# One decoder layer on one core: the second phase's entry reordered (first input split before the keys' evictions, values stored from ScalarE's queue, late weights loaded later)

## The chip, the cores and the metric

One NeuronCore of a Trainium2 chip runs the whole program in one launch. The metric is device time in microseconds, median over the runs. Matmuls run on TensorE (PE), evictions and elementwise work on VectorE (DVE), ScalarE (ACT) and GpSimd (POOL); SyncE (SP) computes nothing here and issues nearly all the DMAs.

## The reference, cut to what matters

The input is 2 sequences of 2048 rows of 512 numbers. A state-space mixer with its residual comes first, then cross attention over 77 context rows, then a quantised feed-forward network, a layer norm after each:

```python
x = layernorm(x + attn(x))                       # mixer: the first phase of the kernel
qh, kh, vh = heads(x @ Wq), heads(ctx @ Wk), heads(ctx @ Wv)   # 16 heads of 64
out = softmax(qh @ kh.T / 8) @ vh                # per head, over 77 context rows
x = layernorm(x + out @ Wo + bo)
h = layernorm(x) * g1 + n1
h = bitlinear(h, w1) + b1                        # rounded to 8 bits, weights -1, 0, 1
h = layernorm(gelu(h)) * g2 + n2
x = layernorm(x + bitlinear(h, w2) + b2)
```

## The kernel before, in words

The kernel has two phases. The first (`mixer`) makes the rows after the mixer and stores them in DRAM as `x1`; it also leaves in SBUF the products of the context with Wk and Wv (tile `late`), Wq (in `wide`), and in DRAM the whole-number weights w1 and w2. The second phase (`attention_ffn`, line 1363 on) is what the change touches.

**Folding.** Instead of making queries, the second phase multiplies Wq into the keys once for each sequence b, giving `kf`, so that scores are one product of the input rows with `kf`; and Wo into the values, giving `vw`. A product to be kept exactly is kept as two f16 halves: ScalarE evicts the high half (`fold_keys_high`, L1778; `fold_values_high`, L1787), VectorE then makes the low half (`fold_keys_low`, L1931; `fold_values_low`, L1939). Folding the keys of a sequence takes 12 groups of matmuls (L1647) in PSUM banks 3 to 6, folding the values 10 (L1660 to L1666). The semaphores fold_full, fold_hi and fold_lo count the groups of both. PE may be four groups ahead of VectorE. There is room for one sequence's `vw`: that of sequence 1 is made first (turn 0), stored to DRAM (`values_out`, L1520) and read back when row tile 16 comes; that of sequence 0 is then made in its place (turn 1), and `fold_values_high(0)` waits for the store.

**Turns.** The 4096 rows go in 32 tiles x of 128 rows. Each engine runs its own fixed list in a loop over turns m = -2 to 40; one turn does a different step for each of several tiles (`scores(m)`, `exponentials(m - 1)`, `output_product(m - 2)`, `first_product(m - 3)` and so on). The engines meet through semaphores only, so within an engine the order written in its list is the order of its work, and an instruction that waits holds up all that stands behind it. The same holds for SP's list of DMAs.

**The path of one tile.** SP loads the rows (`load`, L1489, issued in turn x - 1, with four buffers); ScalarE makes the high half in `xt` (`x_high`, L1794, in turn x - 2), VectorE the low half (`x_low`, L1964, in turn x - 1); SP issues a DMA that transposes both into `xT` (`turn_x`, L1496); PE makes the scores in three groups (L1682 to L1684), the first in turn x - 1, the two others in turn x. VectorE takes maxima (L1972) and subtracts them (L1980), ScalarE takes the exponential (L1800), VectorE sums and inverts (L1988, L1995), GpSimd divides (L1591), ScalarE copies the part over column 128 of each pair (`p_rest`, L1809), PE transposes in three groups (`turn_p`, L1726; evicted by `p_high` L1823 and `p_low` L2002) and multiplies by `vw` (`output_product`, L1742 to L1744). After the two norms and the gain g1 and bias n1 the rows are rounded (L1843, L1850) and `turn_hq` (L1503) transposes them by DMA; `first_product` (L1697) with w1 needs that transposed tile; `hidden` (L2102) adds b1. `hidden_gain` and `hidden_bias` on GpSimd use g2 and n2; `second_product` (L1710) uses w2.

**Late weights.** SP's list begins with bo (L1535). In turn -1 it loads Wo (L1524) ahead of the first rows; in turn 0 b2, g1, n1 ahead of tile 1's rows; in turn 1 w1 (over Wq's place), b1, g2, n2 ahead of tile 2's rows; in turn 2 w2 (over Wo's place, after the last folding) ahead of tile 3's rows. A row of 512 or 2048 numbers is written to all 128 partitions, 256 KB or 1 MB. In turn 0 `values_out` stands between `load(1)` and `turn_x(1)`, and waits for VectorE's last low half of the values.

**Entry.** After Wq is transposed (L1635, evicted by L1896 and L2173) ScalarE and VectorE evict the keys of sequence 0 before their loops begin, so ahead of `x_high(0)` and `x_low(0)`.

Of the kernel before, what the change touches and what calls it, by code (L numbers as in the profile page):

```python
# [13 lines left out]
P = 128  # L14
# [3 lines left out]
KD = DM // P  # L18
# [1339 lines left out]
ROWS = 10  # L1358
KFOLDS = KD * 3
# [3 lines left out]
def attention_ffn(nc, x1_d, vw_d, wo_d, w12_d, wide, late, k127, ident, bo_d, g1_d, n1_d, b1_d, g2_d, n2_d, b2_d, out_d, stored, B, NB):  # L1363
# [5 lines left out]
    with ctx:  # L1369
        def sb(name, shape, dt=F32):  # L1370
# [49 lines left out]
        k1, k2 = spare[:, 40:44], spare[:, 44:48]  # L1420

        S = {n: ctx.enter_context(nc.semaphore("a_" + n)) for n in (
            "held bo_in rows_in const_set wo_in w1_in w2_in wq_T wqT_act wqT_dve fold_full fold_hi fold_lo vw_out vw_in0 vw_in1 "
            "xa_in0 xa_in1 xa_in2 xa_in3 x_hi x_lo xT_in scores maxed reduced p_exp sums inverse p_done p_rest p_T p_hi p_lo wo_full "
            "c_sum c_stat c_mean c_var pw_c c_shift c_norm x2b_set "
            "d_stat d_mean d_var pw_d d_shift d_norm d_gain d_bias d_max d_clip d_inv d_scale d_round hq_set hqT_in "
# [50 lines left out]

        @block.sync
        def _(sp):
            def rows(*pairs):  # L1480
                for dst, src in pairs:
                    sp.dma_start(dst[:, :], src.partition_broadcast(P)).then_inc(S["rows_in"], 16)

            def load(x):
                if not on(x):
                    return
                after(sp, "c_sum", x - 3)
                after(sp, "x_lo", x - 3)
                sp.dma_start(xa[:, x % 4, :], x1_d[x * P:(x + 1) * P, :]).then_inc(S[f"xa_in{x % 4}"], 16)  # L1489

            def turn_x(x):
                if not on(x):
                    return
                sp.wait_ge(S["x_lo"], x + 1)
                after(sp, "scores", x * 3)
                sp.dma_start(xT[:, :, :], xt[:, :, :].rearrange("p s n -> p (s n)"), transpose=True).then_inc(S["xT_in"], 16)  # L1496

            def turn_hq(x):
                if not on(x):
                    return  # L1500
                sp.wait_ge(S["hq_set"], x + 1)
                after(sp, "f1_full", x * 4)
                sp.dma_start(hqT[:, :, :], hq, transpose=True).then_inc(S["hqT_in"], 16)  # L1503

            def turn_h2(x):
                if not on(x):
                    return
                sp.wait_ge(S["h2_set"], x + 1)
                after(sp, "f2_full", x)
                sp.dma_start(h2T[:, :, :], h2q[:, :], transpose=True).then_inc(S["h2T_in"], 16)  # L1510

            def store(x):
                if not on(x):
                    return
                sp.wait_ge(S["f_norm"], x + 1)
                sp.dma_start(out_d[x * P:(x + 1) * P, :], ob[:, x % 2, :]).then_inc(S[f"stored{x % 2}"], 16)

            def values_out():
                sp.wait_ge(S["fold_lo"], KFOLDS + ROWS)
                sp.dma_start(vw_d, vw[:, :, :, :]).then_inc(S["vw_out"], 16)  # L1520

            def late_weights(m):
                if m == -1:
                    sp.dma_start(wo, wo_d.rearrange("(k p) n -> p k n", p=P)).then_inc(S["wo_in"], 16)  # L1524
                elif m == 0:
                    rows((b2, b2_d), (g1, g1_d), (n1, n1_d))
                elif m == 1:
                    sp.wait_ge(S["wq_T"], KI)
                    sp.dma_start(w1q.rearrange("p k n -> p (k n)"), w12_d[0].rearrange("p i n -> p (i n)")).then_inc(S["w1_in"], 16)
                    rows((b1, b1_d), (g2, g2_d), (n2, n2_d))  # L1530
                elif m == 2:
                    sp.wait_ge(S["fold_full"], 2 * KFOLDS + 2 * ROWS)
                    sp.dma_start(w2q.rearrange("p k n -> p (k n)"), w12_d[1].rearrange("p i n -> p (i n)")).then_inc(S["w2_in"], 16)

            sp.dma_start(bo[:, :], bo_d.partition_broadcast(P)).then_inc(S["bo_in"], 16)  # L1535

            for m in turns:
                late_weights(m)
                turn_hq(m - 4)
                load(m + 1)  # L1540
                turn_h2(m - 6)
                store(m - 8)
                if m == 0:
                    values_out()
                turn_x(m + 1)
            for s in range(2):
                sp.wait_ge(S[f"stored{s}"], 16 * NCH // 2)

# [2 lines left out]
        def _(pool):  # L1551
# [50 lines left out]
            def hidden_gain(x):  # L1602
                if not on(x):
                    return
                if x == 0:
                    pool.wait_ge(S["rows_in"], 6 * 16)
                hid = h1[:, x % 2, :]
                pool.wait_ge(S["h_norm"], x + 1)
                pool.tensor_tensor(hid, hid, g2[:, :], ALU.mult).then_inc(S["g2_mul"], 1)  # L1609
# [162 lines left out]
        def _(act):  # L1772
            def fold_keys_high(b, k):

                for gr in range(3):
                    g, made, w, cols = fold_part(b, k, gr)
                    act.wait_ge(S["fold_full"], g + 1)
                    act.activation(kf[:, b, 0, k, cols], made[:, 0:w], ACT.Copy, scale=KSCALE).then_inc(S["fold_hi"], 1)  # L1778

            def fold_values_high(b):  # L1780

                if b == 0:
                    act.wait_ge(S["vw_out"], 16)
                for i in range(ROWS):
                    g, made = value_part(b, i)
                    act.wait_ge(S["fold_full"], g + 1)
                    act.activation(vw[:, 0, i, :], made[:, :], ACT.Copy, scale=KSCALE).then_inc(S["fold_hi"], 1)  # L1787

            def x_high(x):
                if not on(x):  # L1790
                    return
                act.wait_ge(S[f"xa_in{x % 4}"], 16 * (x // 4 + 1))
                after(act, "xT_in", 16 * x)
                act.activation(xt[:, 0, :], xa[:, x % 4, :], ACT.Copy).then_inc(S["x_hi"], 1)  # L1794
# [7 lines left out]
            def p_rest(x):  # L1802
                if not on(x):
                    return
                if x == 0:
                    act.wait_ge(S["const_set"], 4)
                act.wait_ge(S["p_done"], x + 1)
                after(act, "p_T", x * 3)
                act.activation(rest[:, :].rearrange("p (j m) -> p j m", j=PAIRS)[:, :, 0:PW - P],  # L1809
                               probs(x).rearrange("p (j m) -> p j m", j=PAIRS)[:, :, P:PW], ACT.Copy).then_inc(S["p_rest"], 1)  # L1810
# [83 lines left out]
            for j in range(0, KI, 2):  # L1894
                act.wait_ge(S["wq_T"], j + 1)
                act.activation(wqT[:, j, :], bank[j][:, :], ACT.Copy).then_inc(S["wqT_act"], 1)  # L1896
            for k in range(KD):
                fold_keys_high(0, k)
            for m in turns:
                exponentials(m - 1)  # L1900
                gelu(m - 4)
                d_normed(m - 3)
                squares(m - 4)
                hidden_norm(m - 4)
                d_round(m - 3)
                d_whole(m - 3)
                hidden_round(m - 5)
                p_rest(m - 1)
                if m == 1:
                    for k in range(KD):  # L1910
                        fold_keys_high(1, k)
                    fold_values_high(0)
                p_high(m - 1, 0)
                hidden_whole(m - 5)
                p_high(m - 1, 1)
                c_normed(m - 2)
                if m == 0:
                    fold_values_high(1)
                x_high(m + 2)
                f_normed(m - 7)  # L1920
                p_high(m - 1, 2)

# [2 lines left out]
        def _(dve):  # L1925
# [167 lines left out]
            def hidden(x, gr):  # L2093
                if not on(x):
                    return
                if gr == 0:
                    if x == 0:
                        dve.wait_ge(S["rows_in"], 6 * 16)
                    dve.wait_ge(S["d_inv"], x * 2 + 2)
                    after(dve, "h2_set", x - 1)  # L2100
                dve.wait_ge(S["f1_full"], x * 4 + gr + 1)
                dve.scalar_tensor_tensor(out=h1[:, x % 2, gr * 512:(gr + 1) * 512], in0=bank[5 + gr % 2][:, :], scalar=k1[:, x % 4:x % 4 + 1],  # L2102
                                         in1=b1[:, gr * 512:(gr + 1) * 512], op0=ALU.mult, op1=ALU.add).then_inc(S["h1_set"], 1)
# [67 lines left out]
            for j in range(1, KI, 2):  # L2171
                dve.wait_ge(S["wq_T"], j + 1)
                dve.tensor_copy(wqT[:, j, :], bank[j][:, :]).then_inc(S["wqT_dve"], 1)  # L2173
            for k in range(KD):
                fold_keys_low(0, k)
            for m in turns:
                hidden(m - 4, 1)
                p_low(m - 2, 1)
# [12 lines left out]
                d_gain(m - 3)  # L2191
                f_shift(m - 7)
                x_low(m + 1)
                d_bias(m - 3)
                e_var(m - 4)
                exp_inverse(m - 1)
# [83 lines left out]
```

## Time and profile before

Median of 3 runs 2537.2 us (2537.01 to 2540.58). The profiled execution took 2536.97 us, its span is 2535.2 us.

| stretch of the span | us | PE busy | DVE busy | ACT busy | POOL busy | granted PE clock |
|---|---|---|---|---|---|---|
| first phase, 0 to 1709.6 | 1709.6 | 1677.94 | 1447.04 | 1211.88 | 528.31 | 1.00 |
| change of phase, to 1716.2 | 6.6 | 0.00 | 2.26 | 0.00 | 0.55 | 0.65 |
| entry of the second phase, to 1853 | 136.8 | 107.76 | 72.98 | 53.10 | 16.79 | 0.88 |
| rest, to 2535.2 | 682.2 | 622.74 | 555.78 | 578.97 | 453.41 | 0.98 |

Each line is one stretch; busy times are microseconds of each engine in it, and the clock is the share of TensorE's full speed (2.4 GHz) that was granted. In a row of the timeline further down the first number is the start, the second the time from the first start to the last end of the instructions merged in it; a bracket gives the idle time of that engine just before and what ended it. `SPq` rows are SP's issues of DMAs. "Late", `wide` and `a_...` are the program's names of tiles; `a_b` stands for the rows b1 and b2, `a_g` and `a_n` for gains and biases, `a_w` for the tile that holds first Wo and then w2, `wide<-w_whole` for w1, `wide<-x` for a tile of input rows, `a_x` for x2 and `a_h` for h1.

### The profile page before, as it was taken

To read this page: it belongs to the slowest core of one execution; us is meant where nothing else is said; L and a number is where in the kernel's file an instruction comes from. 1 tells how busy PE (TensorE), PEld (TensorE's weight loads), DVE (VectorE), ACT (ScalarE), POOL (GpSimd) and SP (SyncE) were. 2 spreads that over 40 slices of the span, in tenths; PEclk is the share of its full clock that TensorE was granted. 3 is DMA by queue.
4 is the path that set the end of the run, shared out by engine and by line. 5 is a ranking of instruction groups with operands and counts; after the bars stand their busy time and mean duration, and the time that the engine had idled before them with its cause. 6 is when DMAs were issued, how large, how long until landed. Compare 5 with 4: busy or idle time off the path is not lost. (4 is left out here: it accounts for less than half of the span.)

```text
span 2535.2 us, 42700 instructions
## 1 busy us (share of the span) xinstructions
PE 2408.4 (95%) x14774; PEld 1385.9 (55%) x14774; DVE 2078.1 (82%) x3979; ACT 1844.0 (73%) x2868; POOL 999.1 (39%) x1209
## 2 busy tenths in 40 slices
PE   7999999999999999999999999986799999999984
PEld 4556566566566656655656656654445444454431
DVE  7999788788889988988878888853688888888874
ACT  7877587587578768758757657732388888888884
POOL 1222233233333323324323333410166666666674
PEclk9999999999999999999999999997999999999997
DMA  6564342343243344434233214215223333333322
GB/s 188 163 206 143 125 146 94 132 154 130 77 143 133 102 151 150 150 125 141 76 118 128 106 56 173 88 50 184 76 49 66 67 66 107 67 69 68 67 46 61
DMA packets 211736, 281.50 MB, mean 111 GB/s; under 512 B 127680, under 2 KB 153408, under 8 KB 202560
## 3 DMA queue, kind: packets, MB, share of 16 engines
q1 hardware_dynamic: 210976, 276.14, 34.7%
q8 instruction: 118, 1.93, 0.3%
q10 hardware_dynamic: 544, 2.62, 0.3%
q14 instruction: 98, 0.80, 0.1%
HBM read 212.66 MB, written 36.70 MB: 98 GB/s over the span
## 5 line engine op out<-in xcount | busy, mean ns | idle before, releaser
L982 DVE SCALAR_TENSOR_TENSOR m_xbc<-m_raw,m_cw,m_xbc 128x512 f32<-128x512 f32 x960 | 810.6, 845 | 145.5 <-ACT m_xbc L753 122.5
L212 PE MATMUL m_pj<-m_xs,wide 128*128 128x512 f16 x1536 | 583.8, 380 | 0.8 <-ACT m_xbc L753 0.8
L213 PE MATMUL m_pj<-m_xs,wide 128*128 128x512 f16 x1536 | 583.1, 380 | 0.0
L214 PE MATMUL m_pj<-m_xs,wide 128*128 128x512 f16 x1536 | 583.1, 380 | 0.0
L410 POOL COPY m_tails<-m_raw 128x3 f32<-128x3 f32 x320 | 90.6, 283 | 748.4 <-ACT m_xbc L753 748.0
L752 ACT ACTIVATE m_raw<-m_pj 128x512 f32<-128x512 f32 x320 | 189.1, 591 | 190.7 <-PE m_pj L214 190.3
L758 ACT ACTIVATE m_xbc<-m_xbc 128x512 f32<-128x512 f32 x320 | 201.0, 628 | 75.9 <-DVE m_xbc L982 74.9
L214 PEld LDWEIGHTS m_pj<-m_xs,wide 128*128 128x128 f16 x1536 | 150.5, 98 | 182.0 <-issue 1.4
L753 ACT ACTIVATE m_xbc<-m_pj,m_cb,m_cw 128x512 f32<-128x512 f32 x320 | 246.9, 771 | 0.0
L212 PEld LDWEIGHTS m_pj<-m_xs,wide 128*128 128x128 f16 x1536 | 153.6, 100 | 160.7 <-issue 8.5
L213 PEld LDWEIGHTS m_pj<-m_xs,wide 128*128 128x128 f16 x1536 | 150.5, 98 | 152.6 <-issue 1.1
L786 ACT ACTIVATE m_dec<-m_cumB,m_ncum 128x128 f32<-128x128 f32 x512 | 162.1, 390 | 0.7
L1560 POOL TENSOR_TENSOR late<-late,a_half 128x1 f32<-128x1 f32 x128 | 69.4, 550 | 230.7 <-DVE late L2116 162.2
L1609 POOL TENSOR_TENSOR a_h<-a_h,a_g 128x2048 f32<-128x2048 f32 x32 | 145.6, 4548 | 14.4 <-ACT a_h L1872 14.4
L1697 PE MATMUL a_bank<-wide,a_hqT 128*128 128x512 bf16 x512 | 131.5, 385 | 16.1 <-DMA a_hqT<-late 13.8
L1682 PE MATMUL a_bank<-a_kf,a_xT 128*128 128x462 f16 (+1 forms) x384 | 131.0, 341 | 16.0 <-DMA a_xT<-a_xt 16.0
L1710 PE MATMUL a_bank<-a_w,a_h2T 128*128 128x512 bf16 x512 | 119.0, 387 | 27.9 <-DMA a_h2T<-a_h2q 27.8
L1616 POOL TENSOR_TENSOR a_h<-a_h,a_n 128x2048 f32<-128x2048 f32 x32 | 145.2, 4538 | 0.2
L438 POOL TENSOR_TENSOR m_sqsum<-m_sqsum,m_sq 128x512 f32<-128x512 f32 x56 | 72.1, 1288 | 169.7 <-ACT m_sq L772 169.7
L763 ACT ACTIVATE m_zb<-m_pj 128x512 f32<-128x512 f32 x64 | 37.8, 591 | 128.4 <-PE m_pj L214 128.4
L1742 PE MATMUL a_bank<-a_vw,a_PT 128*128 128x512 f16 x320 | 121.9, 381 | 9.5 <-DVE late L2150 8.7
L431 POOL TENSOR_TENSOR m_ybuf<-m_xD,m_yi 128x512 f32<-128x512 f32 x64 | 103.6, 1618 | 69.5 <-DVE m_yhl L1128 56.8
(240 smaller groups left out, 5459.6 us busy)
## 6 DMA issues: line engine op xcount, KB each, us to landing
wide<-parts SPq DMA_DIRECT2D x56, 1536.0 KB, 8.1
m_cumB<-cums SPq DMA_DIRECT2D x64, 512.0 KB, 3.8
m_ecB<-ecums SPq DMA_DIRECT2D x128, 128.0 KB, 3.0
parts<-wide SPq DMA_DIRECT2D x8, 1536.0 KB, 7.8
m_xin<-in_x SPq DMA_DIRECT2D x8, 1024.0 KB, 11.0
m_xr<-in_x SPq DMA_DIRECT2D x8, 1024.0 KB, 7.2
late<-in_w1T SPq DMA_DIRECT2D x16, 512.0 KB, 5.4
x<-m_xr SPq DMA_DIRECT2D x32, 256.0 KB, 2.0
```

The lines of the kernel that those rows point to most:

```text
L212: eng.matmul(out, ahi(k), bhi(k), start=(k == 0), stop=False)
L213: eng.matmul(out, ahi(k), blo(k), start=False, stop=False)
L214: mm = eng.matmul(out, alo(k), bhi(k), start=False, stop=(k == n - 1))
L752: act.activation(raw[t % 2][:, CONV - 1:CONV - 1 + T], pj[t % 2][:, :], ACT.Copy, scale=1 / WSCALE)
L753: act.activation(xbc[n % 2][:, t * T:(t + 1) * T], pj[t % 2][:, :], ACT.Identity, scale=cw3[:, ch:ch + 1], bias=cb[:, ch:ch + 1]).then_inc ...
L758: act.activation(xbc[n % 2][:, t * T:(t + 1) * T], xbc[n % 2][:, t * T:(t + 1) * T], ACT.Silu).then_inc(S["silu"], 1)
L786: ins = act.activation(dec[:, h, c * P:(c + 1) * P], cumB[:, h, c * P:(c + 1) * P], ACT.Exp, bias=column("ncum", it, h, c))
L982: dve.scalar_tensor_tensor(out=acc, in0=raw[t % 2][:, k:k + T], scalar=cw[:, ch:ch + 1, k], in1=acc, op0=ALU.mult, op1=ALU.add).then_inc(S ...
L1609: pool.tensor_tensor(hid, hid, g2[:, :], ALU.mult).then_inc(S["g2_mul"], 1)
L1616: pool.tensor_tensor(hid, hid, n2[:, :], ALU.add).then_inc(S["n2_add"], 1)
L1682: pe.matmul(bank[gr][:, 0:w], xT[:, k, :], kf[:, b, 0, k, cols], start=(k == 0), stop=False)
L1697: mm = pe.matmul(bank[5 + gr % 2][:, :], hqT[:, k, :], w1q[:, k, gr * 512:(gr + 1) * 512], start=(k == 0), stop=(k == KD - 1))
```

## The change

In the second phase, on four engines' lists; no arithmetic changes. ScalarE evicts the keys of sequence 0 after `x_high(0)` (in turn -2), VectorE after `x_low(0)` (in turn -1). `p_rest(0)` moves behind the evictions of turn 1. The store of the values' product is issued by ScalarE after its evictions of sequence 1's values, where it waits for the last low half. On SP, bo moves from the head to behind Wo, and every late weight moves behind that turn's `load` and `turn_x`. Rows g1, n1, b2 now come in turn 1 ahead of w1, b1 in turn 2, and g2, n2 and w2 in turn 3. b1 and the pair g2, n2 get semaphores of their own.

```diff
@@ SP
-            def values_out():
-                sp.wait_ge(S["fold_lo"], KFOLDS + ROWS)
-                sp.dma_start(vw_d, vw[:, :, :, :]).then_inc(S["vw_out"], 16)
-
             def late_weights(m):
                 if m == -1:
                     sp.dma_start(wo, wo_d.rearrange("(k p) n -> p k n", p=P)).then_inc(S["wo_in"], 16)
-                elif m == 0:
-                    rows((b2, b2_d), (g1, g1_d), (n1, n1_d))
+                    sp.dma_start(bo[:, :], bo_d.partition_broadcast(P)).then_inc(S["bo_in"], 16)
                 elif m == 1:
+                    rows("rows_in", (g1, g1_d), (n1, n1_d), (b2, b2_d))
                     sp.wait_ge(S["wq_T"], KI)
                     sp.dma_start(w1q.rearrange("p k n -> p (k n)"), w12_d[0].rearrange("p i n -> p (i n)")).then_inc(S["w1_in"], 16)
-                    rows((b1, b1_d), (g2, g2_d), (n2, n2_d))
                 elif m == 2:
+                    rows("b1_in", (b1, b1_d))
+                elif m == 3:
+                    rows("late_in", (g2, g2_d), (n2, n2_d))
                     sp.wait_ge(S["fold_full"], 2 * KFOLDS + 2 * ROWS)
                     sp.dma_start(w2q.rearrange("p k n -> p (k n)"), w12_d[1].rearrange("p i n -> p (i n)")).then_inc(S["w2_in"], 16)
 
-            sp.dma_start(bo[:, :], bo_d.partition_broadcast(P)).then_inc(S["bo_in"], 16)
-
             for m in turns:
-                late_weights(m)
                 turn_hq(m - 4)
                 load(m + 1)
                 turn_h2(m - 6)
                 store(m - 8)
-                if m == 0:
-                    values_out()
                 turn_x(m + 1)
+                late_weights(m)
@@ ScalarE, fold_values_high
+                if b == 1:
+                    act.wait_ge(S["fold_lo"], KFOLDS + ROWS)
+                    act.dma_start(vw_d, vw[:, :, :, :]).then_inc(S["vw_out"], 16)
@@ ScalarE, its list
-            for k in range(KD):
-                fold_keys_high(0, k)
             for m in turns:
...
                 hidden_round(m - 5)
-                p_rest(m - 1)
                 if m == 1:
                     for k in range(KD):
                         fold_keys_high(1, k)
                     fold_values_high(0)
+                p_rest(m - 1)
...
                 x_high(m + 2)
+                if m == -2:
+                    for k in range(KD):
+                        fold_keys_high(0, k)
@@ VectorE, its list
-            for k in range(KD):
-                fold_keys_low(0, k)
             for m in turns:
...
                 x_low(m + 1)
+                if m == -1:
+                    for k in range(KD):
+                        fold_keys_low(0, k)
```

## Rows read from the trace of the kernel before

**Rows 1.** SP's DMA issues in the timeline: start us, us of issuing, operation.

```profile
1732.82 1.35 SPq L1496 DMA_TRANSPOSE a_xT<-a_xt  x1
...
1754.88 0.33 SPq L1520 DMA_DIRECT2D vw_parts<-a_vw  x1
1755.33 4.36 SPq L1496 DMA_TRANSPOSE a_xT<-a_xt  x1
1759.73 1.36 SPq L1529 DMA_DIRECT2D wide<-w_whole  x1
...
1763.90 0.60 SPq L1489 DMA_DIRECT2D wide<-x  x1
...
1829.84 1.23 SPq L1496 DMA_TRANSPOSE a_xT<-a_xt  x1
```

**Rows 2.** PE in the timeline: start us, us, instructions, idle before and its end.

```profile
1736.04 0.56 PE L1682 MATMUL a_bank<-a_kf,a_xT 128*128 128x462 f16 x1 [4.98 <-DMA a_xT<-a_xt]
...
1764.51 0.57 PE L1682 MATMUL a_bank<-a_kf,a_xT 128*128 128x462 f16 x1 [11.04 <-DMA a_xT<-a_xt]
...
1786.96 7.32 PE L1647 MATMUL a_bank<-late,a_h 128*128 128x154 f32 x42 [10.61 <-DVE a_kf L1931]
...
1813.78 0.39 PE L1742 MATMUL a_bank<-a_vw,a_PT 128*128 128x512 f16 x1 [0.89 <-DVE a_PT L2002]
...
1836.86 1.03 PE L1697 MATMUL a_bank<-wide,a_hqT 128*128 128x512 bf16 x4
```

**Rows 3.** ScalarE in the timeline, same columns.

```profile
1722.26 0.60 ACT L1896 ACTIVATE a_h<-a_bank 128x512 f32<-128x512 f32 x1 [0.90 <-PE a_bank L1635]
...
1731.43 0.62 ACT L1794 ACTIVATE a_xt<-wide 128x512 f16<-128x512 f32 x1
...
1779.55 1.21 ACT L1800 ACTIVATE a_pr<-a_pr 128x1232 f32<-128x1232 f32 x1
...
1832.93 0.63 ACT L1850 ACTIVATE late<-a_hx 128x512 bf16<-128x512 f32 x1
```

**Rows 4.** VectorE in the timeline, same columns.

```profile
1730.38 1.81 DVE L1931 SCALAR_TENSOR_TENSOR a_kf<-a_bank,a_kf 128x462 f16<-128x462 f32 x3 [0.29 <-ACT a_kf L1778]
...
1755.31 0.63 DVE L1980 TENSOR_TENSOR a_pr<-a_bank,a_hm 128x462 f32<-128x462 f32 x1
...
1769.35 0.64 DVE L1972 TENSOR_REDUCE a_hm<-a_bank 128x6 f32<-128x462 f32 x1 [12.47 <-PE a_bank L1684]
...
1786.27 2.12 DVE L1931 SCALAR_TENSOR_TENSOR a_kf<-a_bank,a_kf 128x462 f16<-128x462 f32 x4 [1.86 <-ACT a_kf L1778]
```

**Rows 5.** DMA issues of 1716 to 1717 us: operation, KB, us to landing.

```profile
a_w<-in_Wo SPq DMA_DIRECT2D x1, 2048.0 KB, 10.3
a_bo<-in_bo SPq DMA_DIRECT2D x1, 256.0 KB, 4.8
```

**Rows 6.** DMA issues of 1754 to 1758 us, same columns.

```profile
vw_parts<-a_vw SPq DMA_DIRECT2D x1, 2560.0 KB, 8.1
a_xT<-a_xt SPq DMA_TRANSPOSE x1, 9.1
```

**Rows 7.** DMA issues of 1759 to 1800 us, same columns.

```profile
wide<-w_whole SPq DMA_DIRECT2D x1, 2048.0 KB, 11.2
...
a_n<-in_ln_b SPq DMA_DIRECT2D x1, 1024.0 KB, 15.2
wide<-x SPq DMA_DIRECT2D x1, 256.0 KB, 15.1
```

**Rows 8.** Stretches: from:to, length; busy us of each engine; granted clock, DMA.

```profile
1736.00:1739.00 3.00, 2.96 (x8) 1.19 (x9) 0.00 (x0) 0.00 (x0) 0.00 (x0) 0.51 0.93 227
1764.50:1769.50 5.00, 5.00 (x14) 1.95 (x15) 0.15 (x1) 0.00 (x0) 0.00 (x0) 0.50 1.00 415
...
2139.00:2142.00 3.00, 1.78 (x9) 0.84 (x10) 1.67 (x5) 2.99 (x4) 0.03 (x1) 1.00 0.44 132
```

**Rows 9.** PE in the timeline of turn 16's neighbourhood.

```profile
2140.22 3.63 PE L1710 MATMUL a_bank<-a_w,a_h2T 128*128 128x512 bf16 x16 [3.09 <-DMA a_h2T<-a_h2q]
```

More of the change, by code:

```diff
@@ L1422, in attention_ffn @@
         S = {n: ctx.enter_context(nc.semaphore("a_" + n)) for n in (
-            "held bo_in rows_in const_set wo_in w1_in w2_in wq_T wqT_act wqT_dve fold_full fold_hi fold_lo vw_out vw_in0 vw_in1 "
+            "held bo_in rows_in b1_in late_in const_set wo_in w1_in w2_in wq_T wqT_act wqT_dve fold_full fold_hi fold_lo vw_out vw_in0 vw_in1 "
             "xa_in0 xa_in1 xa_in2 xa_in3 x_hi x_lo xT_in scores maxed reduced p_exp sums inverse p_done p_rest p_T p_hi p_lo wo_full "
@@ L1479, in _, with rows @@
         def _(sp):
-            def rows(*pairs):
+            def rows(name, *pairs):
                 for dst, src in pairs:
-                    sp.dma_start(dst[:, :], src.partition_broadcast(P)).then_inc(S["rows_in"], 16)
+                    sp.dma_start(dst[:, :], src.partition_broadcast(P)).then_inc(S[name], 16)
             def load(x):
@@ L1605, in hidden_gain @@
                 if x == 0:
-                    pool.wait_ge(S["rows_in"], 6 * 16)
+                    pool.wait_ge(S["late_in"], 2 * 16)
                 hid = h1[:, x % 2, :]
@@ L2097, in hidden @@
                     if x == 0:
-                        dve.wait_ge(S["rows_in"], 6 * 16)
+                        dve.wait_ge(S["b1_in"], 16)
                     dve.wait_ge(S["d_inv"], x * 2 + 2)
```

## The prediction, made before the changed kernel ran

> **What bounds the kernel now.** I read the stretches first: the first phase and the rest of the second keep PE busy 98% and 91% of the time, while the entry, 136.8 us, has 29 us without a matmul. The page's chain of waits says the same: DMA and issue have shares there that they have nowhere else. The change touches the entry alone, so the question is how many microseconds earlier the loop of turns gets going, and what the moved loads take back. Next, PE's gaps in the entry [rows 2]: 4.98 us before the first scores (waiting for the transposed tile 0), 11.04 before tile 1's scores (tile 1's transposition), 10.61 within the second folding of keys (VectorE's evictions), 0.89 before the first output product. Then SP's list [rows 1] against DMA landings [rows 5 to 7], to see why. Tile 1's transposition is issued at 1755.33, right behind the values' store, and lands 9.1 us later because the store's 2560 KB go first (8.1) [rows 6]. Then w1, b1, g2, n2 (5 MB) are issued, and tile 2's rows behind them at 1763.90 need 15.1 us [rows 1, 7]: they land at 1779.0. ScalarE, whose list has x_high(2) ahead of exponentials(0), starts that exponential only at 1779.55 [rows 3], although VectorE's last subtraction for it, the operation after the maximum of 1769.35 [rows 4], is over at about 1770.4. All of turn 1, the second folding included, hangs on that.
>
> **The change part by part**, in the times of the profiled execution.
>
> *The head.* Tile 0's rows are now the first DMA; ScalarE evicts its last Wq bank until 1722.86 and then spends 0.62 on x_high(0) [rows 3], where it now idles until 1723.49. x_low(0) runs to 1724.3, its transposition lands at about 1727.5 (3.1 us), long before the keys are ready. VectorE starts the keys' low halves some 0.2 us later but has gaps of 0.29 between them; they still end at about 1732.2 (1730.38 + 1.81) [rows 4]. So tile 0's scores start at 1732.25 instead of 1736.04: 3.8 us. PE then has idled 1.2 us instead of 4.98. After 4.98 us of idling its clock was 0.51 for 3 us; after 3.09 us of idling elsewhere it was 1.00 [rows 8, 9]. I take full speed: half of 3.0, 1.5 us more. Scores(0) end at 1738.4 instead of 1743.7, gain 5.3.
>
> *Wo and bo.* Wo is issued at 1725.6 behind that transposition. It landed 10.3 us after issue with bo ahead of it [rows 5], so now at about 1736.0, bo and tile 1's rows by 1737.5. Folding the values needs both at 1738.4: hidden, by 1 to 2 us only. If Wo took the longest landing of such a load, 15.2 [rows 7], everything would move 3 us.
>
> *Tile 1 and the store.* PE folds the values for 9.75 us, to 1748.15. Tile 1's rows land by 1737.5, x_low(1) ends by 1739.4, and its transposition, no longer behind the store, has landed at 1742.6. So scores(1, 0) wait only for VectorE's subtraction, which was over 2.5 us after PE's last folding (1755.31 + 0.63 against 1764.51 - 11.04) [rows 2, 4]: they start at 1750.7, gain 13.8. From their first matmul to the maximum it took 4.84 us (1764.51 to 1769.35) at clock 0.50 [rows 2, 4, 8]; after 2.5 us of idling I take full clock, 2.5 us, gain 2.3. ScalarE waits some 1.4 us for VectorE, issues the store (0.33 on SP [rows 1]) at 1749.6, then does x_high(2); queued behind is exponentials(0), not due before 1754.4. That wait is free; without this cover it would cost 2.
>
> The Trainium skill, Trainium Kernel Development and Optimization, section Key Constraints, speaks against this part: DMAs from all queues run on the same engines, so another queue saves only the time of issuing, which would be 0.33 here. The trace shows that what SP pays is the wait in front of the issue, with tile 1 ready at 1742 and behind it; the sum goes by that.
>
> *Tile 2's rows* are issued at 1740.9, behind nothing large, and land by 1744. So the exponential starts when VectorE has subtracted, 1754.4, against 1779.55 [rows 3]: 25.2 us.
>
> *Second folding.* PE enters it after scores(1) at 1756.9 (36 products in 6.2 us at full clock). VectorE is ready at 1759.5 (exponential 1.2, sums 1.4, split of tile 2 0.6, inverse, two maxima and a subtraction) instead of 1786.27 [rows 4], for the evictions no longer stand behind p_rest(0) and through it behind GpSimd's 2.26 us of division. PE, four banks ahead, is just not stopped: 64 matmuls of 0.134 end at 1765.5 instead of 1794.28 (1786.96 + 7.32) [rows 2]. Gain 28.8. Store read-back is no issue: the store lands by 1758, the place is needed at 1767. Folding the values and the turn of p(0) keep their lengths; p_rest(0), 0.4 us behind the last eviction, lies beside p's first transposition.
>
> *Tile 3's rows* stand behind w1 and three small rows issued at about 1759, landing by 1771, needed at 1781. So PE's 0.89 us before the first output product [rows 2] goes too: gain 29.6 there, to be kept by everything behind.
>
> *What is taken back.* In turn 3, g2, n2 and w2 (4 MB) go out right behind tile 4's transposition, 1829.84 + 1.23 [rows 1], and ahead of turn_hq(0), whose rows are ready at 1833.56 (1832.93 + 0.63) [rows 3]. I go on in the old times here, since up to there PE is back to back from 1813.78. Three landings show that SP's DMAs land in order: tile 1's transposition 1.4 us behind the store [rows 6], tile 2's rows right behind n2 [rows 7], both far longer than alone. Rate: from w1's landing (1759.73 + 11.2 = 1770.9) to tile 2's rows (1779.0) 3.25 MB took 8.1 us, 2.5 per MB [rows 1, 7]. Tile 4's transposition is over at 1832.9; 4 MB are 10.0, and 1.5 pass to the landing as from tile 1's transposition (1764.4) to w1's (1770.9, 5.0 of it data). w2 lands at 1844.4, the transposed hq at 1845.2 to 1845.8. PE wanted it at 1836.86 [rows 2]: a stall of 8.3 to 8.9, taken as 8.3; bounds 5.7 (no delay behind tile 4's transposition) and 10 (the whole 5.25 MB in 19.25 us). Nothing absorbs it: PE's list, VectorE's hidden(0, 0) and with it exponentials(3) stand behind. Tile 5's rows land 0.7 later, before ScalarE wants them. After such a gap the clock is half for 5 us [rows 8]; PE loses 2.5, the ScalarE chain that follows (exponential, GELU) about 1.5. Taken: 1.5.
>
> The Trainium skill, DMA: Bandwidth & Descriptors, section Where 436 GB/s comes from, has HBM's share for a core, about 358 GB/s, bind such loads; an estimate by it is 11.7 us for these 4 MB and a time 1.7 us longer. The trace disagrees, moving 415 GB/s in one stretch [rows 8].
>
> **Sum.** 29.6 - 8.3 - 1.5 = 19.8. The profiled execution took 2536.97, the median is 2537.2: 2517.2 us.
>
> **Rivals.**
> (a) No stall in turn 3: the transposed hq doesn't queue behind the weights. For it: each transposition uses the ring for little. Against: [rows 6] show one doing just that. Time: 2537.0 - 29.6 = 2507.4.
> (b) The opening gives less: tile 0's rows land as late as before (some 1727.6, then behind bo and Wo), ScalarE waits 4.7 us with all keys' evictions behind it, and Wo, issued later still, adds to it. For it: Wo has little margin. Against: nothing is ahead of tile 0's rows now. 4.7 to 8 us lost: 2522 to 2525; with the clock low at both gaps as well, 3.8 more, 2529.
> (c) The other side: the stall is larger than the gain. A row spread over all partitions may be slow: bo's 256 KB took 4.8 us [rows 5]. If g2 and n2 scale by that, they take 38.4 us, w2 5.0 behind them; hq lands at 1832.9 + 38.4 + 5.0 + 2.9 = 1879.2, the stall is 42.3, the sum 29.6 - 42.3 - 1.5 = -14.2: 2551. It decides from 12 us per row on (stall 28.1). Against: n2 and its like took about 2.5 us each once flowing [rows 7].
> (d) It doesn't do what it says: tile 2's rows remain late because SP stands in turn_x(1). It would need tile 1's rows to land after 1765; weighed within (b).
>
> **Chances.** Forecast 0.80; (a) 0.10; (b), (d) 0.07; (c) 0.03. The forecast's own bounds: 29.6 - 5.7 - 0 = 23.9 gives 2513; Wo 2 late, one gap at low clock 1.5, stall 10, clock 2.5 gives 29.6 - 16.0 = 13.6, 2523.4. Reaching a little to both sides: 2510 to 2525.5. A measurement tells 0.2% (5.1 us) from no change: faster 0.94, within 0.02, slower 0.04; only (c) and a worse (b) are not faster.
>
> **What would show it.** Right: scores(0) at about 1732 and scores(1, 0) at about 1751 without waiting for a DMA; exponentials(0) at about 1754; the second folding uninterrupted, over at about 1765; the first output product at about 1784; then one gap of some 8 us before the first L1697, ended by the transposed hq. Wrong: a gap at L1660 (Wo or bo late), at the first x_high, at fold_values_high(0) (store late), no gap or one above 10 us at L1697, or gaps in turns 4 to 6 that are not there now.

## The result, and the profile after

The changed kernel takes 2521.28 us (median of 4 runs, 2517.88 to 2522.94) against 2538.89 us for the kernel before on the same chips; the ratio is 0.9926, interval 0.9914 to 0.9937. Its profiled execution took 2520.72 us, 16.25 less than the one that the prediction counted from, where 19.8 had been forecast; the median fell by 17.6.

The page of the changed kernel, its first two parts in extract: no engine does less work, the span is shorter.

```profile
span 2519.0 us, 42700 instructions
...
PE 2407.0 (96%) x14774; PEld 1384.8 (55%) x14774; DVE 2077.6 (82%) x3979; ACT 1844.5 (73%) x2868; POOL 998.0 (40%) x1209
```

SP's issues after, from the timeline (start, us of issuing), to be laid beside [rows 1]:

```profile
1716.64 0.32 SPq L1489 DMA_DIRECT2D wide<-x  x1
1724.77 1.35 SPq L1496 DMA_TRANSPOSE a_xT<-a_xt  x1
1726.18 0.56 SPq L1520 DMA_DIRECT2D a_w<-in_Wo  x1
...
1739.82 1.44 SPq L1496 DMA_TRANSPOSE a_xT<-a_xt  x1
1741.33 0.55 SPq L1489 DMA_DIRECT2D wide<-x  x1
...
1802.23 0.57 SPq L1482 DMA_DIRECT2D a_g<-in_ln_g  x1
1802.85 0.43 SPq L1482 DMA_DIRECT2D a_n<-in_ln_b  x1
1803.33 0.43 SPq L1531 DMA_DIRECT2D a_w<-w_whole  x1
1804.69 1.23 SPq L1503 DMA_TRANSPOSE a_hqT<-late  x1
...
1833.48 1.19 SPq L1503 DMA_TRANSPOSE a_hqT<-late  x1
```

Tile 0's transposition goes out 8 us earlier (1724.77 for 1732.82), tile 1's 15.5 us earlier, and tile 2's rows at 1741.33 instead of 1763.90. The rows from 1802.23 to 1804.69 are the debt: 4 MB, and the first transposed hq behind them.

PE after, from the timeline; a bracket is the idle time before and what ended it. It is to be laid beside [rows 2]:

```profile
1732.98 0.36 PE L1676 MATMUL a_bank<-a_kf,a_xT 128*128 128x462 f16 x1 [1.27 <-DVE a_kf L1929]
...
1751.60 0.35 PE L1676 MATMUL a_bank<-a_kf,a_xT 128*128 128x462 f16 x1 [2.63 <-DVE a_pr L1978]
...
1757.86 8.59 PE L1641 MATMUL a_bank<-late,a_h 128*128 128x154 f32 x64
...
1815.75 1.86 PE L1691 MATMUL a_bank<-wide,a_hqT 128*128 128x512 bf16 x4 [7.62 <-DMA a_hqT<-late]
```

The waits of 4.98 and 11.04 us for transposed tiles have become 1.27 and 2.63 us for VectorE; the second folding, broken by 10.61 us before, is one run of 64 matmuls; and a new gap of 7.62 us stands before the first L1691. ScalarE's first exponential starts 24.4 us earlier than before (1779.55 in [rows 3]):

```profile
1755.19 1.23 ACT L1797 ACTIVATE a_pr<-a_pr 128x1232 f32<-128x1232 f32 x1 [3.71 <-DVE a_pr L1978]
```

What PE waits for in the new gap, DMA issues with KB and us to landing:

```profile
a_w<-w_whole SPq DMA_DIRECT2D x1, 2048.0 KB, 11.6
a_g<-in_ln_g SPq DMA_DIRECT2D x1, 1024.0 KB, 4.9
a_n<-in_ln_b SPq DMA_DIRECT2D x1, 1024.0 KB, 6.8
a_hqT<-late SPq DMA_TRANSPOSE x1, 10.9
```

g2 lands at 1807.1, n2 at 1809.65 (2.5 later), w2 at 1814.9, the transposed hq, 10.9 us after its issue, at 1815.6. The last number of this stretch is what the DMA engines moved, in GB/s:

```profile
1806.00:1810.00 4.00, 2.13 (x11) 0.88 (x9) 2.68 (x7) 0.42 (x1) 0.55 (x1) 1.00 1.04 428
```

The Trainium skill, DMA: Bandwidth & Descriptors, section Where 436 GB/s comes from, sets about 358 GB/s for a core's share of HBM. Only one core runs this program, and for it the measurement decides: 428 GB/s.

Where the time went shows in the times at which SP issues turn_hq(x). In the kernel before, the first two were:

```profile
1833.59 1.19 SPq L1503 DMA_TRANSPOSE a_hqT<-late  x1
...
1852.16 1.19 SPq L1503 DMA_TRANSPOSE a_hqT<-late  x1
```

Before minus after is 28.9 us for x = 0 (1833.59 - 1804.69), 18.7 for x = 1 to 11, 18.3 for 12 to 14, 16.5 for 15 to 26, about 16.2 for 27 to 31. So three things: a gain of 28.9, a loss of 10.2 in turn 3, and a second loss of 1.8 near the values' read-back, beside two small steps of 0.5 and 0.4.

### The profile page after: what moved, and what is told of

The parts are those of the page before. It is cut to its first block and busy times, and to the rows that moved or that the text cites. A ratio compares the mean times of both kernels' runs of the same rounds, so it can differ in the third digit from the quotient of the medians.

```text
span 2519.0 us, 42700 instructions
## 1 busy us (share of the span) xinstructions
PE 2407.0 (96%) x14774; PEld 1384.8 (55%) x14774; DVE 2077.6 (82%) x3979; ACT 1844.5 (73%) x2868; POOL 998.0 (40%) x1209
## 5 line engine op out<-in xcount | busy, mean ns | idle before, releaser
L1691 PE MATMUL a_bank<-wide,a_hqT 128*128 128x512 bf16 x512 | 133.9, 390 | 24.1 <-DMA a_hqT<-late 22.1
```

Source lines behind the costliest of these rows:

```text
L1691: mm = pe.matmul(bank[5 + gr % 2][:, :], hqT[:, k, :], w1q[:, k, gr * 512:(gr + 1) * 512], start=(k == 0), stop=(k == KD - 1))
```

## The experiments

**Method.** The executions of one kernel differ by some microseconds, and the kernels ran on different chips, on which the kernel before took 2537.5 to 2540.7 us; each ratio is against the kernel before on the same chip. A difference of one to three microseconds between two medians below therefore says little. So each kernel is also read by two distances in its profile. The first, the entry, is from the end of the transposition of Wq, where the keys' folding starts, to PE's first transposition of p(0), the whole way through the entry: 82.7 us before (1805.35 - 1722.66), 54.2 after (1777.52 - 1723.30). The second is the loss of turn 3: what the difference of turn_hq's issue against the kernel before drops by from x = 0 to x = 1. Both come from one profiled execution of each kernel.

| kernel | median us | ratio to before | entry | loss of turn 3 |
|---|---|---|---|---|
| changed | 2521.28 | 0.9926 | 54.2 | 10.2 |
| all_gap | 2509.92 | 0.9882 | 55.9 | 0.0 |
| all_gap_again | 2509.13 | 0.9883 | 54.2 | 0.0 |
| w2_gap | 2512.32 | 0.9893 | 55.9 | 3.0 |
| rows_gap | 2515.06 | 0.9902 | 55.9 | 4.6 |
| store_sp | 2531.22 | 0.9966 | 64.1 | 10.0 |
| keys_first | 2524.52 | 0.9941 | 60.8 | 8.9 |
| prest | 2521.66 | 0.9929 | 57.4 | 9.9 |
| store_act_alone | 2526.02 | 0.9952 | 73.7 | 0.0 |
| weights_alone | 2537.29 | 0.9994 | 73.2 | 10.0 |
| fill_hq | 2525.70 | 0.9951 | 54.2 | 13.7 |

**1. all_gap: the 5 MB in the stretch in which SP's queue is idle.**

```diff
-                elif m == 2:
-                    rows("b1_in", (b1, b1_d))
-                elif m == 3:
-                    rows("late_in", (g2, g2_d), (n2, n2_d))
-                    ...
+            def between(m):
+                if m == 2:
+                    rows("b1_in", (b1, b1_d))
+                    rows("late_in", (g2, g2_d), (n2, n2_d))
+                    sp.wait_ge(S["fold_full"], 2 * KFOLDS + 2 * ROWS)
+                    sp.dma_start(w2q...)
...
                 store(m - 8)
+                between(m)
                 turn_x(m + 1)
```

> The changed kernel with b1, g2, n2 and w2 (5 MB) issued in turn 2 between the rows' load and the transposition, a stretch in which SP's queue was idle for 24 us, instead of b1 in turn 2 and the 4 MB in turn 3 behind the transposition. Theory (the gap of 7.6 us before the first L1697 is the 4 MB in front of the transposed hq, and the clock then costs 2.6 more): the transposed hq lands 2.4 us after its issue, no gap, PE's clock stays full, the time falls by 10.2 us to about 2511, 28 us under the kernel before. Rival (the gap belongs to the first hq itself or to w1, not to bytes in front): gap and time stay, 2521.

SP's timeline of this kernel (start, us of issuing):

```profile
1761.76 0.43 SPq L1489 DMA_DIRECT2D wide<-x  x1
1762.23 1.22 SPq L1482 DMA_DIRECT2D a_b<-in_b  x1
1763.49 0.85 SPq L1482 DMA_DIRECT2D a_g<-in_ln_g  x1
1764.38 0.67 SPq L1482 DMA_DIRECT2D a_n<-in_ln_b  x1
1776.36 0.33 SPq L1532 DMA_DIRECT2D a_w<-w_whole  x1
1785.83 1.23 SPq L1496 DMA_TRANSPOSE a_xT<-a_xt  x1
```

And who PE waited for from 1780 to 1850 (us, times, longest):

```profile
PE a_bank L1693 <- DMA a_hqT<-late: 1.3, 2, 0.9
```

n2 lands at 1780.8 (16.4 us after its issue), w2 at 1785.7 (9.3), and the next transposition goes out at 1785.83. The 7.6 us are gone, and so is all of turn 3's loss: 11.4 us in the median (11.2 by the ratios) for the 10.2 expected. Measured again: 2509.13, expected as

> The kernel with b1, g2, n2 and w2 in turn 2 between load and transposition once more, on the same chip as the kernels with fills: 2509 to 2511 if the first measurement holds; in its profile the clock may stay or fall at the two gaps of 2.6 and 3 us, each fall costing 1.6 to 1.7.

**2. w2_gap and rows_gap: half of the bytes.** One leaves g2 and n2 in turn 3, the other w2; the other 2 MB go into turn 2 ahead of the transposition, and b1 stays behind it.

```diff
 # w2_gap                                        # rows_gap
                 elif m == 3:
                     rows("late_in", ...)        # moved to turn 2 in rows_gap
-                    sp.dma_start(w2q...)        # moved to turn 2 in w2_gap
```

> The changed kernel with w2 alone (2 MB) moved from turn 3 into turn 2 between load and transposition; g2 and n2 stay in turn 3. Theory (in order, 2.5 us per MB): gap 7.6 - 5.0 = 2.6 us, too short for the clock to fall, so 7.6 us of the 10.2 come back, about 2513.7. Rival (rows spread over all partitions are the slow part of the 4 MB): the gap stays above 5 us and the clock falls, 2518 or more.

> The changed kernel with g2 and n2 (2 MB, spread over the partitions) moved into turn 2 between load and transposition; w2 stays in turn 3. Theory: same bytes left in front as with w2 moved, so gap 2.6 us and about 2513.7. Rival (rows slow): gap under 1 us, about 2511.5. Rival (w2 slow): gap above 5 us, 2518.

PE's gap in w2_gap, from its timeline:

```profile
1811.51 1.02 PE L1695 MATMUL a_bank<-wide,a_hqT 128*128 128x512 bf16 x4 [2.84 <-DMA a_hqT<-late]
```

and in rows_gap:

```profile
1810.80 1.02 PE L1695 MATMUL a_bank<-wide,a_hqT 128*128 128x512 bf16 x4 [3.23 <-DMA a_hqT<-late]
```

Both within 0.7 us of the 2.6 expected, rows spread over the partitions and w2 alike: it is bytes in front that count. The loss of turn 3 was 3.0 and 4.6, the medians 1.4 us under and over the 2513.7 expected. The 1.4 us by which the second exceeds its gap came with a lower clock, against the expectation that such a gap is too short for that. The 3 us behind the gap in w2_gap and in rows_gap, the granted clock is the third number from the end:

```profile
1811.51:1814.51 3.00, 3.00 (x17) 1.79 (x18) 1.83 (x4) 1.50 (x3) 0.00 (x0) 1.00 0.00 0
```

```profile
1810.80:1813.80 3.00, 3.00 (x12) 1.55 (x13) 1.26 (x3) 1.38 (x3) 0.00 (x0) 0.70 0.00 0
```

**3. store_sp: the values' store back on SP.**

```diff
+                if m == 0:
+                    values_out()
                 turn_x(m + 1)
...
-                if b == 1:
-                    act.wait_ge(S["fold_lo"], KFOLDS + ROWS)
-                    act.dma_start(vw_d, ...)
```

> The changed kernel with the values' store put back on SP between load(1) and the transposition of tile 1, all else as changed. Theory (SP's wait for VectorE and then 2560 KB stand in front of tile 1's transposition): it is issued at about 1751 and lands 9 us later at 1760, scores(1, 0) start 8.5 us later and at half clock, 2.3 more: about 11 us lost, 2532. Rival (another queue saves only the time of issuing): 0.3 us, 2521.5.

PE's timeline:

```profile
1759.02 0.57 PE L1682 MATMUL a_bank<-a_kf,a_xT 128*128 128x462 f16 x1 [11.07 <-DMA a_xT<-a_xt]
...
1786.36 0.63 PE L1726 MATMUL a_bank<-ident,a_pr 128*128 128x128 f32 x4 [1.49 <-issue]
...
1824.60 1.87 PE L1697 MATMUL a_bank<-wide,a_hqT 128*128 128x512 bf16 x4 [7.63 <-DMA a_hqT<-late]
```

The 11 us gap of [rows 2] is back (11.07 for 11.04), and the entry is 9.9 us longer, as is the median, for 11 expected. The Trainium skill, Trainium Kernel Development and Optimization, section Key Constraints, says that issuing from another queue saves only the issue's own time: 0.33 us here. The measured 9.9 are what stands behind the store on SP: tile 1's transposition went out only at 1750.15, when VectorE was done (1739.82 in the changed kernel), and landed 8.8 us later, where tile 4's in the changed kernel, with nothing in front, took 3.0. On ScalarE nothing urgent stands behind the store.

**4. keys_first: the head undone.**

```diff
+            for k in range(KD):
+                fold_keys_high(0, k)      # and fold_keys_low on VectorE
             for m in turns:
...
-                if m == -2:
-                    for k in range(KD):
-                        fold_keys_high(0, k)
```

> The changed kernel with the keys' evictions put back ahead of the loops, so ahead of the first input's split; all else as changed. Theory: tile 0's transposition is issued at about 1732.8 again, scores(0) wait for it until 1736 at half clock (5.3 us), and Wo and bo, now behind that transposition, land at about 1745, 1.3 us after the scores: 6 to 6.6 us lost, about 2527.5. Rival (a later Wo hides the head's gain, or the head was worth nothing): within 1 us of 2521.3.

PE's timeline:

```profile
1735.63 0.57 PE L1676 MATMUL a_bank<-a_kf,a_xT 128*128 128x462 f16 x1 [5.05 <-DMA a_xT<-a_xt]
...
1744.56 1.10 PE L1654 MATMUL a_bank<-a_bo,a_first 128*128 128x512 f32 x2 [1.09 <-DMA a_bo<-in_bo]
...
1757.00 0.36 PE L1676 MATMUL a_bank<-a_kf,a_xT 128*128 128x462 f16 x1 [2.62 <-DVE a_pr L1977]
```

Both mechanisms are there: the wait for tile 0 with the slower clock, and 1.09 us for bo, which comes in behind Wo. The entry is 6.5 us longer (60.75 for 54.22), as expected. The median missed the expectation: it rose by 3.2 only (3.8 by the ratios) for about 6.2. Turn 3 lost 1.3 less here, and the executions of the two kernels don't overlap (2523.05 to 2526.02 against 2517.88 to 2522.94) but come close. Why the median shows little more than half of the entry's loss stays open.

**5. prest: p_rest(0) back ahead of the evictions.**

```diff
                 hidden_round(m - 5)
+                p_rest(m - 1)
                 if m == 1:
                     ...
-                p_rest(m - 1)
```

> The changed kernel with p_rest(0) put back ahead of the second folding's evictions; all else as changed. Theory: the evictions wait for GpSimd's division, over at about 1761, so begin some 2.5 us later; PE is four banks ahead and stops for about 2 us: 2523.3. Rival (PE's lead covers it): no difference, 2521.3. Rival (the clock falls as well): 4 us, 2525.

PE's timeline:

```profile
1761.85 5.78 PE L1641 MATMUL a_bank<-late,a_h 128*128 128x154 f32 x42 [1.27 <-DVE a_kf L1929]
```

PE stops for 1.27 us for 2 expected, and the entry is 1.5 us longer than all_gap's, whose clock ran alike. The median, 2521.66, shows none of it: a gain seen in the trace and too small for these runs.

**6. store_act_alone: only that edit, on the kernel before** (the diff of 3 the other way round, on the old lists).

> The kernel before with one edit: the values' store issued by ScalarE as in the change; head, late weights and p_rest as before. Theory: tile 1's transposition goes out at 1742 and lands at 1745, scores(1, 0) start at 1756 at full clock; w1, b1, g2, n2 go out from 1743.5 on, tile 2's rows behind them land at about 1760 instead of 1779, exponentials(0) follow at about 1761: some 18 us gained with no gap in turn 3, about 2519 to 2522, as much as the whole change. Rival (the gain needs the weights out of the way of tile 2's rows): under 8 us, 2530 or more.

DMA issues of 1743 to 1756 us, KB and us to landing:

```profile
vw_parts<-a_vw ACTq DMA_DIRECT2D x1, 2560.0 KB, 13.1
...
a_g<-in_ln_g SPq DMA_DIRECT2D x1, 1024.0 KB, 12.4
a_n<-in_ln_b SPq DMA_DIRECT2D x1, 1024.0 KB, 20.8
wide<-x SPq DMA_DIRECT2D x1, 256.0 KB, 20.5
```

2526.0, neither theory's number: some 11 us gained instead of 18. The store did leave SP, but it shared the DMA engines with n2: what had taken 2.5 us per MB took 8.9 (from g2's landing at 1757.0 to n2's at 1765.9 for 1 MB), the store 13.1 us instead of 8.1 [rows 6]. Tile 2's rows landed at 1766.6, not 1760, and the second folding still had a gap of 9.25 us, with the clock at 0.50 in the 3 us behind it. A queue of one's own cures the order, not the bandwidth.

**7. weights_alone: only SP's new order, on the kernel before.**

> The kernel before with one edit: the SP list and semaphores of the change (bo behind Wo, late weights behind each turn's transposition, g2, n2, w2 in turn 3), with the store still on SP, the keys' evictions ahead of the loops and p_rest(0) ahead of the second folding. Theory: tile 2's rows land at about 1766 instead of 1779, which is worth 7 to 9 us, Wo's lateness takes 1.3 and the gap in turn 3 with its clock 10.2: nothing or a little slower than before, 2538 to 2542. Rival (moving the weights is the change's gain): 2530 or less.

2537.29 in 10 runs, ratio 0.9994 (0.9985 to 1.0003): no difference, as expected. The entry is 9.5 us shorter (73.2 for 82.7), turn 3 gives back 10.0. The new places of the weights do let tile 2's rows through: PE's gap of 10.61 us in the second folding [rows 2] is 1.12 here.

```profile
1777.61 5.78 PE L1647 MATMUL a_bank<-late,a_h 128*128 128x154 f32 x42 [1.12 <-DVE a_kf L1931]
```

Alone they gain nothing in the end because their debt in turn 3 is as large as what they give.

**8. fill_hq: PE kept busy in the gap of turn 3.** Matmuls of no use, before the wait.

```diff
+                        fill(bank[5], 16)      # pe.matmul(dst, first, bo) 16 times
                     pe.wait_ge(S["hqT_in"], 16 * (x + 1))
```

> The changed kernel with 16 matmuls of no use (128x512 f32, 0.43 us each, 6.9 us in all) in PE's 7.6 us gap before the first L1691, written to a bank that is free then. Theory (2.6 us behind the gap are the clock, fallen during it): the clock stays 1.00, the gap still ends with the transposed hq, and issue to issue the loss of turn 3 falls from 10.2 to some 7.8: 2.4 us faster, about 2519. Rival (the 2.6 us are a chain on ScalarE and VectorE that the gap makes late): no gain, 2521.3 or slightly more.

PE's timeline, then the stretches of the fill and behind it (from:to, length; busy us of PE, weight loads, DVE, ACT, POOL; granted clock; DMA):

```profile
1807.70 13.90 PE L1665 MATMUL a_bank<-a_bo,a_first 128*128 128x512 f32 x32
```

```profile
1807.70:1821.60 13.90, 13.90 (x33) 6.09 (x33) 0.93 (x2) 0.00 (x0) 0.47 (x1) 1.00 0.57 207
1821.60:1826.00 4.40, 4.35 (x24) 2.42 (x24) 3.39 (x7) 3.06 (x5) 0.00 (x0) 1.00 0.00 0
```

I had the price wrong by two: such a matmul takes two passes of 0.43 us, so the fill ran 13.9 us and 6 beyond the transposed hq. As a version it is slower (2525.7). As a measurement it still answers: PE was held for 13.9 us with the clock at 1.00 and turn 3 lost 13.7, while in the changed kernel a gap of 7.6 lost 10.2 and the stretches behind it ran at reduced clock:

```profile
1814.00:1818.00 4.00, 2.25 (x7) 1.25 (x8) 0.24 (x1) 0.00 (x0) 0.00 (x0) 0.50 0.40 93
1818.00:1822.50 4.50, 4.50 (x16) 2.08 (x15) 2.75 (x6) 3.66 (x6) 0.00 (x0) 0.59 0.02 4
```

So the 2.6 us behind the gap are the clock, not a delay that the other engines would have had anyway. They pass it on: in the changed kernel VectorE, between two steps of `hidden` for tile 0, waits for PE's slow groups, where with the fill it goes from one to the next without a wait.

```profile
1820.21 0.75 DVE L2100 SCALAR_TENSOR_TENSOR a_h<-a_bank,late,a_b 128x512 f32<-128x512 f32 x1 [1.19 <-PE a_bank L1691]
1822.12 0.75 DVE L2100 SCALAR_TENSOR_TENSOR a_h<-a_bank,late,a_b 128x512 f32<-128x512 f32 x1 [0.56 <-PE a_bank L1691]
```

**9. gap_fills and short_fills: the same idea on the best version,** before scores(1, 0) and before second_product(12).

> The kernel with b1, g2, n2 and w2 in turn 2 between load and transposition (2509.9 us, 2508.4 to 2510.3) with two fills of such matmuls: 5 before scores(1, 0), where PE waits 2.6 us for VectorE, and 6 before second_product(12), where it waits 3 us for a transposition behind the values' read-back. Theory: in the profiles the clock fell in some executions at each of these gaps and stayed in others, at 1.6 to 1.7 us a time; filled, it never falls: 1.5 to 3 us faster, about 2507.5, with a narrower spread. Rival (the fills delay what waits behind them as much as the clock gives back): 2510 or more.

2511.47 (0.9894), slower than all_gap's 2509.13 on the same chip: each fill was twice as long as meant and outlasted its gap by some 2 us. With fills of the right length:

> The kernel with b1, g2, n2 and w2 in turn 2 between load and transposition, with fills at the two gaps that fit them: the traces show that such a matmul takes two passes, 0.87 us, so 2 of them (1.7 us) before scores(1, 0) and 3 (2.6 us) before second_product(12). Theory (clock): both gaps end as before with the clock at 1.00 in every execution, so what they cost by the clock, 1.7 at each where it fell, is gone: about 2507.5 against 2509.1 and 2509.9, and the profile shows 12 scores in 2.4 us and second_product(12) in 3.6. Rival (the falls are worth nothing in the median): 2509 to 2510.

2508.78 (2507.89 to 2509.93), ratio 0.9883 (0.9866 to 0.9899). In its profile no clock falls at either place (4 passes in 1.98 us, then 0.71 us idle; second_product(12) in 3.63 us), but 0.3 to 1.1 us under all_gap is within what these runs leave open, and the ratios are equal (0.9883 against 0.9882 and 0.9883). Inconclusive as a gain.

The version to keep is all_gap: 11 to 12 us under the changed kernel, 29 to 31 under the kernel before.

## Why the prediction was right, and where it was not

- **The head.** Scores(0) were forecast at 1732.25 and started at 1732.98, in a second phase that itself began 0.44 us later and spent 0.2 more on Wq. The clock stayed full. Experiment 4 gives 6.5 us for it in the entry, Wo included, and 3.2 in the median.
- **Wo and bo.** Hidden as said: bo landed at 1736.8 and PE wanted it at 1739.2. With the head undone it landed at 1744.4 and cost 1.09 us.
- **Tile 1 and the store.** Scores(1, 0) at 1751.60 for 1750.7, waiting for VectorE. The store's place is worth 9.9 us.
- **Tile 2 and the second folding.** Exponentials(0) at 1755.19 for 1754.4; folding unbroken. The gain up to the first hq, forecast 29.6, was 28.9, and 29.5 when counted from the start of the keys' folding, since the folding began 0.6 us later in this execution.
- **The stall.** The transposed hq was forecast at 1845.2 in old times, 1815.6 in new ones; it landed at 1815.6. That it agrees to the tenth is partly luck: the 4 MB were issued 0.7 us later than forecast and took 0.7 less. The gap is 7.6 and not 8.3 mainly because PE arrived 0.9 us later (1808.13 for 1807.26). Mechanism and rate (2.5 us per MB) stand by experiments 1 and 2; rival (a) would have given 2507.4 and needed the hq to pass the weights.
- **The clock behind it, the step that failed.** Taken as 1.5, against 2.5 for PE itself, on the argument that the ScalarE chain sets the pace there. It was 2.6, about PE's own 2.5: VectorE's `hidden` waits for each group of first_product(0), so at half clock the chain behind it slipped as much as PE (experiment 8). The gap being 0.7 too large in the sum and the clock 1.1 too small, the two together were off by only 0.4: 10.2 for 9.8.
- **The read-back, not in the sum at all.** Its gap of some 3 us was there before [rows 9] with the clock at 1.00; in the changed kernel's profile it was 3.23 us and the clock fell: 1.8 us. The sum had taken everything behind turn 3 as unchanged. That the change causes this fall is not shown: all_gap kept its clock there in one profile and lost it in the other. The 3.6 us between 19.8 and 16.25 are, to about 0.2, this 1.8, two steps of 0.5 and 0.4 whose cause stays open, 0.7 missing at the first hq and 0.4 in turn 3.
- **Rival (c)**, slow rows, is refuted by rows_gap: g2 and n2 weigh no more than w2.

## What to carry to other kernels

A load that is not urgent should go where its queue is otherwise idle, and behind whatever the next engine waits for: look at the stretch after it as well as the stretch before, since a queue that serves in order sends the bill to the next small transfer, here 2.5 us for each megabyte. A long store that waits for its data belongs on a queue whose owner has nothing urgent behind it, but it takes its bandwidth along. Count what an edit gives and what it takes back apart. In the entry the parts nearly add up: the store alone 9.0 us, the loads alone 9.5, the head 6.5 and p_rest(0) 1.5, all together 28.5. In the time the store alone gave 11 us, the loads alone nothing because turn 3 took 10.0 back, all together 17.6, and with the debt moved to idle time 29.

## What the runs showed of the hardware

The same short gap of PE doesn't always cost the same. Before scores(1, 0) PE was idle for 2.6 us in nine profiles: in four (changed, keys_first, fill_hq, all_gap_again) the granted clock stayed 1.00, in five (all_gap, w2_gap, rows_gap, prest, store_act_alone) it fell to about 0.7 in the two 3 us stretches behind. Between kernels that are otherwise alike in the entry (all_gap and all_gap_again, which are the same kernel) this made it 1.6 us longer. A clock of 0.50 is 1.2 GHz and 1.00 is 2.4; a value between is a stretch with some of both. The stretches in all_gap:

```profile
1750.20:1753.20 3.00, 2.98 (x11) 1.35 (x12) 0.80 (x2) 0.00 (x0) 0.00 (x0) 0.70 1.03 437
1753.20:1756.20 3.00, 3.00 (x13) 1.28 (x12) 1.03 (x2) 1.20 (x1) 0.00 (x0) 0.74 0.77 328
```

and in the changed kernel:

```profile
1751.60:1754.60 3.00, 3.00 (x16) 1.53 (x17) 1.24 (x3) 0.00 (x0) 0.00 (x0) 1.00 1.03 437
1754.60:1757.60 3.00, 3.00 (x21) 1.77 (x20) 1.70 (x3) 1.23 (x1) 0.00 (x0) 1.00 0.77 328
```

At the values' read-back it was the same: second_product(12) took 3.63 us in the kernel before, and in the changed one

```profile
2122.09 5.30 PE L1704 MATMUL a_bank<-a_w,a_h2T 128*128 128x512 bf16 x16 [3.23 <-DMA a_h2T<-a_h2q]
```

while in weights_alone the clock fell behind a gap that was shorter than the one of before (2.90 for 3.09). The length of the gap alone doesn't decide it: at this place the clock fell behind gaps of 2.90, 3.02, 3.03, 3.05, 3.10, 3.13 and 3.23 us, and stayed behind 2.95, 2.99, 3.08 and 3.09.

Before scores(1, 0) something earlier goes with it. In the four profiles in which the clock stayed, PE's transposition of Wq, its first work after the change of phase and some 30 us before, had taken 6.42 to 6.63 us; in the five in which it fell, 5.04 to 5.98. So what becomes of the clock at this gap was settled, or at least foreshadowed, before the gap; by what, the runs don't show.

Two such places, 1.6 to 1.7 us each, are of the size of the spread between executions of one kernel. That they make it up was not measured, since only one execution of each is profiled, and another source is at least as large: the first phase, which no edit touches, leaves the keys' folding to start at 1719.6 us in one profile (gap_fills) and at 1723.9 in another (short_fills).
